# Nine bf16 filler matmuls of 128x512 around the second score call of each group

## What was changed

A helper `keep_streaming` waits until the diagonal scores have been copied out of `ps_pt`, and then issues n matmuls of the bf16 identity with the bf16 mask tile `causal`, 128x512 each, into that bank. Nothing reads what they write; the transposes of the probabilities overwrite it. Three run ahead of the second score call of each group, six behind it.

```diff
+            def keep_streaming(g, n):
+
+                wait(pe, diag_ready, g + 1)
+                for _ in range(n):
+                    mm(ps_pt[:], ident_b[:], causal[:])
+
             def turn_probs(g, b):
...
                 if there(g, 1):
                     tok_embed(g + 1)
                     tok_weighted(g + 1)
+                keep_streaming(g, 3)
                 scores(g, 1)
+                keep_streaming(g, 6)
                 if there(g, -1):
                     gate_y(g - 1)
                 if there(g, 1):
```

## What the kernel has to compute

```python
q = jnp.einsum('bsm,hmd->bshd', x, W_Q) + b_Q
k = jnp.einsum('bsm,hmd->bshd', x, W_K) + b_K
v = jnp.einsum('bsm,hmd->bshd', x, W_V) + b_V
scores = jnp.einsum('bqhd,bkhd->bhqk', q, k) * scale
allowed = _odd_causal_mask(scores.shape[-1])   # (j < i) & (j % 2 == 1) | (i == j)
scores = jnp.where(allowed, scores, -jnp.inf)
pattern = jax.nn.softmax(scores, axis=-1)
z = jnp.einsum('bkhd,bhqk->bqhd', v, pattern)
return jnp.einsum('bqhd,hdm->bqm', z, W_O) + b_O
```

## Baseline

| what | value |
|---|---|
| median of 3 runs | 952.84 us (950.37 to 955.05) |
| profiled execution, own time | 947.69 us |
| its span | 945.9 us |
| mean granted TensorE clock | 0.736 of full |
| TensorE matmul busy | 680.6 us (72%) |
| VectorE busy | 505.4 us (53%) |
| ScalarE busy | 308.1 us (33%) |
| GpSimd busy | 406.7 us (43%) |

### Its profile

How to read it: one execution, slowest core, us unless ns; L and a number is a source line. 1 busy time by engine, 2 the same in 40 slices (tenths; PEclk the granted TensorE clock), 3 DMA queues, 4 the chain that set the end, 5 groups by cost and what they waited for, 6 DMA issues and landing times.

```text
span 945.9 us, 15752 instructions
## 1 busy us (share of the span) xinstructions
PE 680.6 (72%) x3848; PEld 567.8 (60%) x3849; DVE 505.4 (53%) x1690; ACT 308.1 (33%) x758; POOL 406.7 (43%) x527
## 2 busy tenths in 40 slices
PE   0468887877878878787787878878621798888810
PEld 0347575776857768577585766867521677667700
DVE  0545658677586775867667586775550222222204
ACT  0133433335333353333424333343201333333300
POOL 7011061542615426144261533514152577777770
PEclk9995767758678586675757667586655977998955
DMA  2900010100101001010010101000003333333009
GB/s 50 172 23 24 1 46 1 45 18 27 45 0 45 22 23 45 0 45 22 23 41 4 45 3 42 14 9 23 0 30 96 80 90 88 90 91 83 27 26 268
DMA packets 73057, 43.18 MB, mean 46 GB/s; under 512 B 31242, under 2 KB 66058, under 8 KB 73034
## 3 DMA queue, kind: packets, MB, share of 16 engines
q1 hardware_dynamic: 63178, 29.12, 13.3%
q0 software_dynamic: 8704, 13.26, 4.1%
q10 hardware_dynamic: 1152, 0.53, 0.2%
HBM read 25.41 MB, written 17.47 MB: 45 GB/s over the span
## 4 chain that ended last, share of the span: by engine, by line
PE 50%; DVE 19%; issue 11%; ACT 9%; SPq 4%; POOL 3%; DMA 2%; DVEq 1%; POOLq 0%; ACTq 0%
PE ps_z L581 17%; PE bank L581 15%; PE ps_scores L581 5%; PE bank L733 5%; DVE row_max L1301 4%; PE bank L753 3%; PE bank L658 2%; PE bank L887 2%; PE bank L907 2%; SPq L369 2%; POOL expert_out L569 2%; DVE pv_even L1343 1%; DVE y L1225 1%; ACT v_even L1022 1%; DVE zn L1347 1%
## 5 line engine op out<-in xcount | busy, mean ns | idle before, releaser
L569 POOL DMA_INDIRECT expert_out<-y_rows,ends x144 | 137.9, 958 | 65.8 <-issue 41.5
L528 POOL DMA_INDIRECT sorted_rows<-rows,slot_u x128 | 126.8, 991 | 52.9 <-issue 39.9
L495 POOL COPY picked_before<-picked_all 128x16 bf16<-128x16 bf16 x16 | 3.1, 196 | 264.3 <-DVE picked L1411 264.3
L581 PEld LDWEIGHTS ps_z<-v_odd,probs_t 128*128 128x128 f32 x512 | 113.1, 333 | 0.6 <-issue 0.6
L581 PE MATMUL ps_z<-v_odd,probs_t 128*128 128x66 f32 x512 | 112.7, 415 | 0.5 <-DVE resid L1353 0.5
L733 PE MATMUL bank<-ident,probs 128*128 128x128 f32 x256 | 67.4, 416 | 26.7 <-ACT zt L1041 12.5
L733 PEld LDWEIGHTS bank<-ident,probs 128*128 128x128 f32 x256 | 46.7, 214 | 39.2 <-issue 32.1
L487 POOL TENSOR_TENSOR resid<-h_tok,bo_bc 128x256 f32 (+1 forms) x16 | 11.6, 723 | 115.4 <-DVE h_tok L1260 115.4
L1035 ACT ACTIVATE probs_t<-bank 128x512 f32<-128x512 f32 x64 | 38.0, 594 | 69.8 <-PE bank L733 69.3
L581 PE MATMUL bank<-y_t,a_bd 128*128 128x128 f32 x256 | 55.6, 407 | 0.0
L581 PEld LDWEIGHTS bank<-y_t,a_bd 128*128 128x128 f32 x256 | 53.5, 317 | 0.0
(11 more groups left out here) (227 smaller groups left out, 1596.8 us busy)
## 6 DMA issues: line engine op xcount, KB each, us to landing
x_rows<-sorted_rows SPq DMA_DIRECT2D x144, 65.0 KB, 1.8
rel_sb<-_fside_BSS_rel_dist_dram SPq DMA_DIRECT2D x32, 128.0 KB
ids_sb<-in_x_dram SPq DMA_DIRECT2D x16, 200.0 KB
expert_out<-y_rows,ends POOLq DMA_INDIRECT x144, 2.1
ew<-in_L_ffn_w_dram SPq DMA_DIRECT2D x4, 512.0 KB, 10.4
sorted_rows<-rows,slot_u POOLq DMA_INDIRECT x128
ew<-expert_out SPq DMA_DIRECT2D x4, 512.0 KB
ew_high<-expert_out SPq DMA_DIRECT2D x4, 512.0 KB
```

The costliest lines, as they stand in the source:

```text
L528: pool.indirect_dma_start(sorted_rows, bass.IndirectOffsetOnAxis(ap=slot_u[:, k, b:b + 1], axis=0), rows[:, k, b, :], None).then_inc(rows_ ...
L569: pool.indirect_dma_start(expert_out, bass.IndirectOffsetOnAxis(ap=ends[:, q, u, 1:2].bitcast(U32), axis=0), y_rows[:, q, u, :], None).the ...
L581: return pe.matmul(out, lhsT, rhs, start=start, stop=stop, skip_group_check=True)
```

## Measured

New time over old: 1.0165, so slower.

| | before | after |
|---|---|---|
| median of 4 runs | 952.07 us (950.37 to 955.05) | 967.83 us (965.85 to 971.02) |
| profiled execution, own time | 947.69 us | 969.19 us |
| mean granted clock | 0.736 | 0.740 |
| TensorE matmul busy | 680.6 us | 709.7 us |

The changed kernel is slower, by a ratio of 1.0165 (95% interval 1.0124 to 1.0206). The time lies just above the predicted range, on the side that was given 0.22. Every ratio here compares a kernel with the kernel before as it ran beside it, and leaves out the runs that fell into the chip's slower state.

A forecast was written before the change was run, and what follows sets the result against it. TensorE was taken to lead most of a group's chain. All held, 6.0 - 1.5 = 4.5 us times 15 groups gave 885 us; only the first part, 1.1 us a group, 936 us. Predicted between: 905 us, range 862 to 965.

The forecast's parts named there:

- the side that was given 0.22: Whole kernel: the outcome that the change makes it slower, chance 0.22, against 0.72 for faster by over 0.5%.
- The price: Six fillers behind the scores take up to 1.8 us and hold back the neighbour product; charged 1.5 us a group.
- the bound of 0.3: Cost of one filler matmul: at most 0.3 us, since two of this form took 0.60 us.
- free in their 1.7 us gap: Ahead of the second score call: three fillers fit into TensorE's 1.7 us of idle time.
- strongest case for slower: Before the probability transposes: 2 us idle remain, the clock falls as before, 15 x 1.5 us are paid: 975 us.
- A clock held through the first value products: First value products fall from 3.52 to about 1.95 us, two probability-transpose calls lose about 0.5 us each: 2.6 us.
- The 3.4 us hoped for from the second half: Clock held to the second value products: these, the transposes of the parts and key products bring some 3.4 us more.

## Looking back

### Why the prediction was wrong

**The main cause.** The changed kernel is slower because the six fillers behind the second score call stand ahead of the neighbour product, and hold it back by 1.10 us in a settled group (7.55 to 8.65 us from VectorE's copy of the diagonal scores, which opens a group, to the token statistics), while the granted clock isn't held for that price. The change took 967.83 us against 952.07 us, a ratio of 1.0165. With the six alone it was 967.16 us, a ratio of 1.0242 to the kernel before as it ran beside them; with the three alone 951.89 us and 1.0033; and with all nine, but the six moved behind the neighbour product, 947.85 us and 1.0018. The intervals of the last two include 1.

**What was right.** The price was read from the right place: the neighbour product feeds the token statistics, and behind these come ScalarE's roots and both exponentials. It was charged at 1.5 us a group and is 1.10 us, which over 15 groups is 16.5 us; the medians lie 15.8 us apart. That these agree so closely is partly luck, since the two profiled executions lie 21.5 us apart. One filler costs 0.22 us and not the bound of 0.3: six took 1.47 us and three 0.81 us, which leaves 0.66 us for three. The Trainium skill, page "TensorE: Matmul & The Clock Gate", Part 1, gives 215.7 ns from start to start for such a matmul at 2.4 GHz, and the trace agrees. The three ahead of the score call were forecast to be free in their 1.7 us gap, and no cost of them could be measured; 1.06 us of the gap stayed idle.

**The step that failed.** The prediction took it that the fillers would keep the clock at its 2.4 GHz level through the first value products at least. These products took 3.52 us before and after, and the mean granted clock went from 0.736 to 0.740. The fillers all run ahead of the neighbour product. The idle time that comes last before the dense work, 2.2 us ahead of the experts' gate, stayed at 2.1 us, and the clock fell 0.1 us behind it in the group read. The prediction named just this as its strongest case for slower and gave it 975 us; the chance of 0.22 was too low for a case that the rows already showed, because none of the nine matmuls was placed in that gap. That this gap matters was shown. With the three fillers ahead of the score call alone the clock was held through the first value products in none of 15 groups; with six more in the gap in 4, and with nine more in it in 7, which brought 941.43 us, a ratio of 0.9885 (0.9812 to 0.9957). With six in the gap on top of the nine of the change, the ratio to the kernel before went from 1.0165 to 1.0057.

**A term that was mis-sized.** A clock held through the first value products was valued at 2.6 us a group. Where it was held, and the first score call ran at full clock too, most groups took 38.3 us, against 38.8 or 39.8 us before, so 0.5 to 1.5 us. TensorE did get faster (two calls of 1.00 and 1.11 us, 2.38 us from start to end, in place of 3.52 us), but VectorE had only 0.72 us of idle time before it reads the products. With the fast products it reads them straight from its own queue, and the rest of the gain becomes idle time of TensorE (2.37 us until the normalised products are there, against 1.05 us in the kernel before), and there, or within 2 us behind it, the clock falls again. Every group behind one of 38.3 us began with a short low stretch on its first score call, which cost 1.2 us (row maxima at 2.99 instead of 1.78 us after the copy). The 3.4 us hoped for from the second half never came: the second value products took 3.52 us in each of these groups.

**The remainder.** The 15 group distances grew by 19.9 us in the profiled executions. Of this, 13.6 us lie ahead of the token statistics: the delay, less what the kernel before already lost there in four groups to a short low stretch. The other 6.3 us go with the return of the clock, which came 20.5 or 23.9 us after its fall before and always 23.9 us in the settled groups after; before, groups with the longer stretch took about 1 us more. No run tests that part by itself. What decides that some groups keep the clock and their neighbours don't, with the same instructions, is left open too.

### What to carry to other kernels

Before you add filler work to hold TensorE's clock, find the idle stretch behind which the clock falls, and put the filler into that stretch, behind every instruction that another engine waits for. Nine matmuls cost 1.65% with six of them ahead of a product that feeds the chain, and nothing measurable with these six behind it; twelve with nine in the right gap gained 1.2%. Value a held clock by the slack of the engine that reads the products, here 0.72 us, and not by what the matmuls themselves save.

### What the runs showed of the hardware

- Between 140 and 640 us TensorE had no idle stretch longer than 2.23 us in the kernel before and 2.10 us in the changed one, and yet the granted clock fell from 1.00 to 0.50 in every group. These longest stretches stand ahead of the gate. In the changed kernel's settled groups the clock fell within 0.2 us of their end, in the kernel before mostly from 0.2 us ahead of their end to 1.2 us behind it. With six fillers in this gap, which leave 0.93 us of it idle, the clock held on through the first value products in 4 of 15 groups, with nine, which leave 0.29 us, in 7; in most others it still fell, 12.9 to 13.8 us behind the diagonal copy.
- Busy TensorE doesn't bring the clock back at once: before, it was busy for all of 352.8 to 358.0 us, on value products of 66 columns and a few others, and stayed at 0.50 until 370.7 us, while the key products of 128 columns ran.
- The time of a group depends on what the clock did in the group before it: with nine fillers in the gap, groups of 38.3 and 40.1 to 40.6 us mostly took turns though their instructions are the same, and in the changed kernel all settled at 40.96 us.
